# Order of the tensor engine's work at the layer borders of a fused attention and feed-forward kernel

## The edit

The attention step of each of the three first products stands in front of the product's first part instead of its last matmul. The first two products run tiles 0 to 14 ahead as before; the third runs tiles 0 to 14 in the first block and tiles 0 to 7 in the other three. After the wait for tile 15's sums the three are ended one after the other with nothing between them.

```diff
+                part = 15 if b == 0 else 8
                 for i in range(3):
+                    attention(n1 + i)
                     wait_read(g, n1 + i - 3)
                     ring_wait(r1 + i)
                     if i == 0:
                         wait_sums(g, 48 * b + 16 * layer + 15)
-                    product(n1 + i, r1 + i, opnd, PROD[i][0], 0, 15)
-                for i in range(3):
-                    attention(n1 + i)
-                    if i == 0:
-                        wait_sums(g, 48 * b + 16 * layer + 16)
-                    product(n1 + i, r1 + i, opnd, PROD[i][0], 15, 16)
+                    product(n1 + i, r1 + i, opnd, PROD[i][0], 0, 15 if i < 2 else part)
+                wait_sums(g, 48 * b + 16 * layer + 16)
+                product(n1, r1, opnd, PROD[0][0], 15, 16)
+                product(n1 + 1, r1 + 1, opnd, PROD[1][0], 15, 16)
+                product(n1 + 2, r1 + 2, opnd, PROD[2][0], part, 16)
```

## What the kernel has to compute

```python
def _L0_attn_ref(x, Wqk, bqk, Wv, bv):
    q, k = split(x @ Wqk + bqk); v = x @ Wv + bv
    attn = softmax(where(causal, q @ k.T / 8, min))
    return attn @ v

def _L0_ffn_ref(x, w1_w, w1_s, w2_w, w2_s, h1_w, h1_s, h2_w, h2_s, w3_w, w3_s):
    h = silu(tlin(x, w1_w, w1_s)) * tlin(x, w2_w, w2_s)     # tlin: (x @ w.T) * s
    h = gelu(tlin(h, h1_w, h1_s)); h = gelu(tlin(h, h2_w, h2_s))
    return tlin(h, w3_w, w3_s)

x = x + _L0_attn_ref(layernorm(x), ...)
x = x + _L0_ffn_ref(layernorm(x), ...)
```

## Where the time went without the edit

| what | us |
|---|---|
| time, median of 2 runs | 3090.03 |
| lowest, highest | 3006.83, 3173.23 |
| profiled execution, its own time | 3036.04 |
| its span on the slowest core (core 0) | 3034.5 |
| spans of the eight cores | 2992.4 to 3034.5 |
| TensorE matmuls busy (core 0) | 2941.4 (97%) |
| VectorE, ScalarE, GpSimd busy | 1175.0, 1219.5, 812.5 |
| matmuls of the seven products, line 1537 (14336) | 1613.0 busy, 8.5 idle before them |

### Profiler output for the unedited kernel

One profiled execution on the slowest core, in us unless ns is written; L12 is line 12 of the kernel. 1 busy time (PEld: TensorE's weight loads), 2 busy tenths in 40 slices (PEclk: granted clock), 3 DMA queues, 4 the chain that ended last, 5 costly groups with the idle time before them and its releaser, 6 DMA issues.

```text
span 3034.5 us, 68156 instructions; the slowest of 8 cores (2992.4 to 3034.5 us)
## 1 busy us (share of the span) xinstructions
PE 2941.4 (97%) x25218; PEld 2095.9 (69%) x25218; DVE 1175.0 (39%) x2949; ACT 1219.5 (40%) x1225; POOL 812.5 (27%) x628
## 2 busy tenths in 40 slices
PE   5989999999999999999999999999999999999999
PEld 2444554488878844688788744688788844888885
DVE  3545444432232255433333354333233355333334
ACT  2244443335444424455555335566566511111110
POOL 3899974968868700000000000000000000000000
PEclk8778899999999999999999999999999999999999
DMA  9767664578878863455566753566566462555555
GB/s 243 235 205 232 197 207 145 161 204 236 232 212 233 230 217 102 122 157 158 145 162 158 198 166 95 133 156 157 148 159 158 124 215 77 137 152 149 154 152 179
DMA packets 348560, 523.70 MB, mean 173 GB/s; under 512 B 30928, under 2 KB 164304, under 8 KB 347216
## 3 DMA queue, kind: packets, MB, share of 16 engines
q1 hardware_dynamic: 322896, 422.73, 52.0%
q0 software_dynamic: 20736, 75.51, 7.7%
q10 hardware_dynamic: 4608, 21.10, 2.0%
HBM read 443.59 MB, written 75.63 MB: 171 GB/s over the span
## 4 chain that ended last, share of the span: by engine, by line
PE 91%; SPq 2%; DVE 2%; DMA 2%; issue 1%; ACT 1%; ACTq 0%; DVEq 0%
PE pf L1537 52%; PE pf L1556 14%; PE pf L1593 5%; PE psc L1461 5%; PE pav L1434 4%; PE pf L1521 4%; PE pf L1516 4%; SPq L1204 1%; DMA ring<-yc 1%; PE pt L1483 1%; DMA k_sp<-kst 1%; PE pn L1493 1%; PE psc L1456 0%; ACTq L2018 0%; ACT ptb L1968 0%
## 5 line engine op out<-in xcount | busy, mean ns | idle before, releaser
L1537 PE MATMUL pf<-opnd,ring 128*128 128x256 bf16 x14336 | 1613.0, 273 | 8.5 <-DVE opnd L1804 4.5
L1537 PEld LDWEIGHTS pf<-opnd,ring 128*128 128x128 fp8e4 x14336 | 1386.9, 98 | 254.0 <-issue 92.6
L1968 ACT ACTIVATE ptb<-psc,mb 128x2048 bf16<-128x2048 f32 x192 | 377.7, 1967 | 301.8 <-PE psc L1461 300.9
L1556 PE MATMUL pf<-xn_fm,ring 128*128 128x512 bf16 x2048 | 454.3, 379 | 2.4 <-DVE xn_fm L1641 1.3
L1556 PEld LDWEIGHTS pf<-xn_fm,ring 128*128 128x128 fp8e4 x2048 | 194.7, 98 | 253.4 <-issue 27.7
L1973 ACT ACTIVATE ptb<-psc,mb 128x1024 bf16<-128x1024 f32 (+3 forms) x256 | 192.8, 791 | 231.3 <-PE psc L1461 222.8
L1521 PE MATMUL pf<-xn_fm,wqk_bf 128*128 128x256 bf16 (+1 forms) x1024 | 212.9, 361 | 4.9 <-DVE xn_fm L1641 3.9
L2082 ACT ACTIVATE opnd<-cc,c_sh 128x512 bf16<-128x512 f32 x128 | 92.4, 722 | 297.8 <-DVE cc L1876 296.7
L1434 PEld LDWEIGHTS pav<-vb,ptb 128*128 128x128 bf16 x4352 | 181.6, 98 | 41.0 <-issue 20.9
L1434 PE MATMUL pav<-vb,ptb 128*128 128x65 bf16 x4352 | 193.0, 194 | 8.7 <-DVE ptb L1686 6.0
L1593 PE MATMUL pf<-ring,opnd 128*128 128x512 fp8e4 x896 | 196.9, 379 | 3.4 <-DMA ring<-yc 3.4
(11 more groups left out here) (92 smaller groups left out, 2058.8 us busy)
## 6 DMA issues: line engine op xcount, KB each, us to landing
ring<-hc SPq DMA_DIRECT2D x512, 256.0 KB, 4.2
ring<-hq SPq DMA_DIRECT2D x384, 256.0 KB, 3.7
qin<-hq POOLq DMA_DIRECT2D x64, 512.0 KB, 6.5
hc<-qsum POOLq DMA_DIRECT2D x64, 512.0 KB, 4.4
ring<-w SPq DMA_DIRECT2D x128, 256.0 KB, 2.8
ring<-yc SPq DMA_DIRECT2D x64, 256.0 KB, 5.8
xbuf<-x_kv ACTq DMA_DIRECT2D x24, 512.0 KB, 8.8
ring<-yq SPq DMA_DIRECT2D x48, 256.0 KB, 3.6
```

Source lines behind the costliest of these rows:

```text
L1537: ins = g.matmul(pf[n % 3][:, 0:256], ring[r % NS][:, k * 128:(k + 1) * 128], opnd[:, slot(m, k), :], start=(k == 0), stop=(k == 15))
L1556: ins = g.matmul(pf[n % 3][:], ring[r % NS][:, (j * 8 + ic) * 128:(j * 8 + ic + 1) * 128], xn_fm0[:, ic, :], start=(ic == 0), stop=(ic == 7))
L1968: g.activation(buf[:], psc[:], AF.Exp, scale=0.125, bias=bias).then_inc(s_exp, 1)
```

## A guess before measuring

TensorE, busy for 97% of the span, was taken to bound the kernel; 1.1 us in the last block and 1 to 3 in the first made 2 to 4 us, from 3020 to 3017 us, range 2990 to 3085.

## Timing with the edit

Run time stayed within half a per cent, down by 0.32%.

| | before | after |
|---|---|---|
| median, us | 3011.23 (42 runs) | 3001.88 (43 runs) |
| lowest, us | 3003.63 | 2992.35 |
| ratio, 95% interval | | 0.9968 (0.9959 to 0.9977) |
| profiled execution: slowest span, us | 3034.5 | 2994.2 |
| mean granted clock of the cores | 0.970 to 0.992 | 0.990 to 0.995 |

The ratio makes the kernel 9.6 us faster (0.0032 of 3011), between 6.9 and 12.3 us. It leaves out executions in which four cores had a lower clock than the other four; the profiled one before is a mild case of this (0.970 to 0.980 against 0.990 to 0.992), so the 40 us between the two profiled executions are no measure of the change.

A forecast was written before the change was run, and what follows sets the result against it.

The forecast's parts named there:

- the ceiling: TensorE's idle time at the eight layer borders before the seven products' matmuls: 4.5, 2.3 and 1.7 us, 8.5 us, 0.3% of 3034.5.
- The last block: Block without attention: eight held back tiles cover the first bank's copy, removing about 0.57 us at each of two borders, 1.1 us.
- The first block: Copy's 0.56 us stays; the 1.60 us wait for sums shrinks only if an attention step moves ahead: 1 to 3 us, both borders.
- In the middle blocks: Borders of the middle blocks: attention work already covers the copy that empties the first bank; no saving was named there.
- The rival: Border's front: score product comes before the previous step's exponential has emptied its banks; about 3032 us; slower by over 2%: 0.03.
- Its price of 2.9 us: Longest wait in rows 1, charged at each of six borders with attention if score products come too early.
- Its 3032 us: Kernel time if score products come too early: 2.9 us for six borders with attention, less the saving.
- the ground of 3020: Assumed time before the change, taken between a fast run of 3007 us and the profiled one of 3036.
- The total of 2 to 4 us: Saving over all borders of last, first and middle blocks together, 0.1%; within 2% had chance 0.95.

## Looking back

### Why the prediction was right in its outcome and wrong in its size

The main cause of the measured 9.6 us is this: at the layer borders before, attention steps stood a few matmuls apart, so the scores of one waited for the exponential of the one before. That cost 6.3 us of idle TensorE at three borders (7.2 us in all before, 0.9 after), 0.9 us more for a mask, and some 2.8 us of matmuls at half clock behind two of the waits. With the steps moved in front at just those three borders the kernel took 0.9966 (0.9951 to 0.9981) of the time before, the whole change 0.9968 (0.9959 to 0.9977); with TensorE's order untouched and only the exponential's table loaded ahead, which cuts two of the waits by 1.28 us each and brings the full clock back behind both on all cores, it took 0.9973 (0.9953 to 0.9993).

The sum that the traces give: exponential 6.3 us (7.2 to 0.9), mask 0.9 (6.0 to 5.1), copies 1.1 (1.7 to 0.6), clock 2.8, together 11.1 us, within the 6.9 to 12.3 that the times give. The 2.8 us is the mean over the eight cores of before of what the score matmuls and the 48 or 32 matmuls behind them took over 0.61 and 5.41 or 3.67 us: 1.4 us at the second border of block 1 and 1.4 at that of block 2.

Point by point:

- TensorE bounds the kernel, and only its idle time at the borders can be won, 8.5 us at most: the first is right, the ceiling was wrong. It was taken from the waits of one line, the products' matmuls. The waits of the scores and values, 7.2 and 6.0 us, stood in the same list of waits, and half of them lay at the same borders. Nor did a ceiling from idle time include the slow matmuls that follow idle time, 2.8 us here.
- The last block wins 0.57 us at each border, 1.1 us in all, since the third product's held back tiles cover the copy of the first bank: right. After, 115 matmuls run without a gap there, and the copies' total fell from 1.7 to 0.6 us.
- The first block wins 1 to 3 us: wrong. At its first border the wait for the last tile's sums went from 1.60 to 1.49 us, at its second it stayed at 2.95 on core 0: the attention work was ahead of the wait in both orders.
- In the middle blocks attention work already covers the copy: true in the old order (with all steps in front and nothing held back one such copy shows, 0.6 us at the first border of block 1), but the step that failed is the conclusion drawn from it, that nothing is to be won there. The prediction reads no row of a border of these blocks, and that is where most of the gain came from, 10.0 of the 11.1 us.
- The rival, that a score product at the front of the border comes before the exponential of the step before, has the mechanism right and the sign wrong: such waits were there before, in the old order, and the new order takes them away. Its price of 2.9 us was that of another wait, the one for the sums; that for the exponential happened to be 2.92, by chance. Its 3032 us are also a slip: six times 2.9 us on the ground of 3020, less the saving of 2 to 4, are 3033 to 3035.
- The total of 2 to 4 us came out at 9.6. The predicted 3017 us against 3001.88 is off by more, as the ground was set at 3020 where the kernel before has a median of 3011.23. That 3001.88 lies in the range of 2990 to 3085 is owed to the width of the range, and not to the sum.

The clock: in the trace of before the granted clock was full until 1494 us, 0.83 in the 4 us with the wait, and 0.50 (1.2 GHz) in the next 5, while 48 matmuls took 7.69 us. The Trainium skill ("TensorE: Matmul & The Clock Gate", Part 1) states that the engine's idle state is the half rate and that activity lifts it. This trace agrees, with 0.50 behind the wait and 0.95 in the 5 us after that.

Two things stay open. Whether holding the third product back adds to the steps in front: alone it took 0.9975 (0.9964 to 0.9987) of the time before, in large part by the same waits, as ten matmuls stood between two steps in place of three and the waits for the exponential fell from 7.2 to 5.7 us. The kernel with both has a ratio of 0.9968, and so has one of the two measurements of the steps alone. In the stretch from block 1 to the end the trace of the kernel with both is 4.8 us shorter than the first trace of the one with the steps alone (1890.0 against 1894.8 us); 1.7 us of copies and 0.9 us of mask account for 2.6 of it, and 1.7 us is the difference in waits for w3's weights (mean 4.0 against 2.3 us in the stretch), which the change doesn't touch. And one of the two measurements of the steps in front alone gave 0.9993 (0.9973 to 1.0014) where the other gave 0.9968 (0.9954 to 0.9982); the reason wasn't found.

### What to carry to other kernels

Read the waits of every line that stands at the places a change touches, not only of the lines it names, and look at one timeline for each kind of place (here: borders with and without attention). When a chain that crosses engines (scores, exponential, scores) is cut into steps laid among other work, the distance between two steps counts: it must be at least what the other engine needs, table load included. A tiny call of the next function, put where the other engine has time, takes the table load out of such a chain.

### What the hardware showed

- Short waits cost the clock on some cores and not on others. Behind the 2.92 us wait six of eight cores had slow matmuls (1.3 to 2.7 us lost), behind 0.86 and 1.91 us close together seven of eight (1.3 to 1.7), behind 2.16 us ten of sixteen (the kernel with only the third product held back, profiled twice), behind 1.91 alone five of sixteen in the same two traces, and behind 1.65, 1.46, 0.69 or 0.63 us none. A wait of 2 to 3 us thus cost up to 1.9 times its length (2.92 and 2.7 us).
- The table load took 1.28 us in each place, and moving it away shortened the wait by 1.27 (2.92 to 1.65) and 1.28 us (1.91 to 0.63). The Trainium skill ("ScalarE: Activation LUTs", What ACT_TABLE_LOAD costs) gives about 1283 ns for the load, with which the trace agrees, and a drain of about 1380 ns on top, which the wait here did not contain: the next function starts 0.01 to 0.02 us behind the load, and the wait fell by the load alone.
- A wait and a slow stretch can trade places: at the second border of the first block some cores of before took 8.48 us for 61 matmuls and then waited 1.28 us for the sums, others 6.82 us and 2.95. The sum is the same.
